# A two-layer graph network on one core: the first stage in another order, with v's copy moved from the vector engine to the scalar engine

## The chip, the core and the metric

The kernel runs on one core of a Trainium2 chip. The metric is the device time of one execution in microseconds (us). TensorE (PE in the profile) multiplies matrices and transposes, VectorE (DVE) and ScalarE (ACT) do elementwise work, reductions and activations, GpSimd (POOL) does elementwise work between tiles in SBUF, and SyncE (SP) issues most of the loads and stores. Each engine has its own queue and runs it strictly in order; engines wait for each other on semaphores.

## What is computed

All tensors are float32. The input x has 64 batches of 128 nodes with 128 features; adj is a 128 x 128 matrix.

```
x = layernorm(x + attention(x, W, adj))        # 4 heads of 32; q, k, v = x @ W
        scores = q k^T / sqrt(32), -inf where adj == 0; softmax; times v
h = relu(adj @ (x @ Wg0 + bg0))
h = relu(adj @ (h @ Wg1 + bg1))
for p in 1..4:                                  # windows of p nodes
    last = LSTM_p over each window of p nodes of h, zero start, last hidden state
    h[:, last node of each window] = last
out = layernorm(x + h)
```

## The kernel before

The program has two stages.

**The first stage** is the attention, the first layernorm and the two graph layers. It works on 16 groups of 4 batches (a tile of 128 x 512). A group g passes through these helpers on TensorE, each followed by a step on another engine that empties its PSUM bank:

- `values(g)` (L517), then `copy_of_v` into v_sb: on VectorE in the kernel before (L1256). `queries(g)` and `keys(g)` (L492, L487 for the first group), then copies on ScalarE (L947, L953).
- `scores(g)` (L460 writes the mask, L469 adds the products) into PSUM banks 0 to 3. VectorE takes the maxima of two pairs of batches (`max_of`, L1233), subtracts them (`shift`, L1239) and so empties the banks; ScalarE takes the exponentials batch by batch (`exps`, L933); VectorE sums them (`sums`, L1248).
- `transposes_of_p(g, b)` for b = 0..3 (L428), copies on ScalarE (`copy_of_pt`, L941), `probs_times_v(g)` (L441), copy on ScalarE (`copy_of_ot`), `attention_rows(g)` (L480), scaling on VectorE (`scaled_attention`, L1271), the residual on POOL, statistics on VectorE (L1281, L1290), scales on POOL, `normalized_x1` on ScalarE (L994).
- `first_layer_y` (L528), a ScalarE copy (L959); `first_layer_h` (L539), a bias on VectorE (L1297) and a relu on ScalarE (L972); `second_layer_y` (L550), a ScalarE copy (L965); `second_layer_h` (L560), a bias on VectorE (L1307) and a relu on ScalarE (L978).

Each engine runs its own list of calls, 16 turns of a loop (`for it in range(TURNS)`), in which each call works on group it minus a lag. The lags say how deep the stage is: in the kernel before, the second layer of group g is multiplied nine turns after its values. After the loop follows a list written out call by call, the tail, in which the last groups are interleaved with the first LSTM steps of the second stage. Banks 4 to 7 are handed round in the order of the table LOOP_USES in the loop and of LAST_USES in the tail: each use waits until the reader of the bank's former use is done (`empty_bank`).

**The second stage** runs the LSTMs on 8 units of 8 batches as 4 pairs. Two chains (c = 0 and 1) alternate: matmuls into four gate banks (`one_token` L592, and `half_hi`, `half_lo`, `inputs`, `begin`, `finish`, L580 and L582), sigmoid and tanh on ScalarE (`gate` L353, `tanh` L361), products on VectorE (`cell_of` L380 and L384, `hidden` L399, `high` L406, `low` L414). Its loop over pairs, and so all that comes behind the tail, is the same in both kernels. The place where the tail ends and this loop begins is called the join below.

A first step of the LSTM on unit c needs only `second_layer_h` of its groups, but its gate banks are those of the first stage: `taken_over(n)` on TensorE waits for the last reader of bank n.

## Time and profile before

| | |
|---|---|
| median of three runs | 474.18 us (474.06 to 474.37) |
| the profiled execution, its own time | 473.87 us |
| its span in the trace | 472.0 us, so 1.87 us lie around the span |
| PE busy | 446.0 us (94%) |
| DVE busy | 400.4 us (85%) |
| ACT busy | 381.1 us (81%) |
| POOL busy | 128.8 us (27%) |

The span is the time from the first to the last instruction in the trace. Busy time is the union of an engine's instructions; instructions of one engine overlap by about 0.1 us where the next one starts, so the time from start to start is a little less than the duration shown. A row of the timeline gives the start, the duration of the merged instructions, the engine, the line and the tiles, and in brackets the engine's idle time ahead of it and what ended it. PEld is TensorE's weight load, which overlaps the matmuls.

### The profile page before, as it was taken

Reading aid. Unit: us, or ns where it says so; the run is one execution under the profiler, and the core shown is the slowest. Engines: PE = TensorE matmul, PEld = TensorE weight load, DVE = VectorE, ACT = ScalarE, POOL = GpSimd, SP = SyncE. Lnnn points to the kernel's source line nnn. Section 1 sums busy time; section 2 is a strip of 40 time slices with the busy share of each in tenths; the row PEclk is TensorE's granted clock in tenths of the full one; section 3 lists DMA queues with packets and bytes.
Section 4 is the critical chain, followed back from the end, with each engine's and each line's share of the span. In section 5 each row is a group of like instructions: output and inputs, shape, how many; then the busy total and the mean of one; then the engine's idle time right before and its main releaser. Section 6 shows DMA issues by size and latency. Waiting matters only on the chain.

```text
span 472.0 us, 10756 instructions
## 1 busy us (share of the span) xinstructions
PE 446.0 (94%) x3840; PEld 379.6 (80%) x3840; DVE 400.4 (85%) x909; ACT 381.1 (81%) x768; POOL 128.8 (27%) x173
## 2 busy tenths in 40 slices
PE   5698999999999999999999999999999999999961
PEld 3577788888888775988997789997689987799951
DVE  1989999999999799767888998879988889988774
ACT  2377898898898899989678788777998788987764
POOL 1358876544554216200000340001320002310004
PEclk9899999999999999999999999999999999999995
DMA  4323332232221110010000001000010001010012
GB/s 124 107 81 114 123 111 72 68 95 87 69 68 46 47 43 5 23 46 1 1 1 1 1 2 44 1 1 22 26 45 1 1 2 44 1 47 1 1 44 90
DMA packets 10851, 20.16 MB, mean 43 GB/s; under 512 B 1584, under 2 KB 2480, under 8 KB 10800
## 3 DMA queue, kind: packets, MB, share of 16 engines
q1 hardware_dynamic: 7632, 15.08, 10.0%
q10 hardware_dynamic: 3168, 4.41, 2.6%
q8 instruction: 31, 0.51, 0.4%
q14 instruction: 20, 0.16, 0.1%
HBM read 11.09 MB, written 4.19 MB: 32 GB/s over the span
## 4 chain that ended last, share of the span: by engine, by line
PE 83%; DVE 10%; issue 2%; ACT 2%; DMA 1%; POOL 0%; ACTq 0%; SPq 0%; DVEq 0%; POOLq 0%
PE psum L580 26%; PE psum L582 18%; PE psum L592 9%; PE psum L428 5%; PE psum L550 3%; PE psum L492 3%; PE psum L560 3%; PE psum L528 3%; PE psum L539 3%; PE psum L441 2%; PE psum L469 2%; PE psum L517 2%; DVE den L1248 2%; DVE pr L1239 2%; DVE mx L1233 2%
## 5 line engine op out<-in xcount | busy, mean ns | idle before, releaser
L353 ACT ACTIVATE k_or_gates<-psum,b_lstm 128x256 f32<-128x256 f32 (+2 forms) x312 | 159.1, 564 | 30.8 <-PE psum L582 19.4
L580 PE MATMUL psum<-h_split,w_hi 128*128 128x256 f32 (+2 forms) x576 | 149.8, 321 | 0.2 <-ACT k_or_gates L353 0.2
L580 PEld LDWEIGHTS psum<-h_split,w_hi 128*128 128x128 f32 x576 | 101.8, 188 | 9.3 <-issue 3.1
L582 PE MATMUL psum<-h_step_split,w_hi 128*128 128x256 f32 (+2 forms) x384 | 101.7, 327 | 1.9 <-DVE h_step_split L406 1.9
L580 PE MATMUL psum<-h_split,w_lo 128*128 128x256 f32 (+2 forms) x288 | 87.0, 306 | 0.0
L582 PEld LDWEIGHTS psum<-h_step_split,w_hi 128*128 128x128 f32 x384 | 66.6, 188 | 8.1 <-DVE h_step_split L406 2.9
L582 PE MATMUL psum<-h_step_split,w_lo 128*128 128x256 f32 (+2 forms) x192 | 58.9, 312 | 0.0
L361 ACT ACTIVATE tanh_c<-cell 128x512 f32<-128x512 f32 (+2 forms) x88 | 45.1, 514 | 16.2 <-DVE cell L384 8.5
L580 PEld LDWEIGHTS psum<-h_split,w_lo 128*128 128x128 f32 x288 | 54.3, 189 | 4.3 <-issue 3.1
L1683 POOL TENSOR_TENSOR h_split<-h_all,h_split 128x512 fp32r<-128x512 f32 x8 | 11.7, 1463 | 157.2 <-DVE h_split L406 157.2
L592 PE MATMUL psum<-h_cols,w_in 128*128 128x512 f32 x96 | 45.9, 593 | 0.0
L941 ACT ACTIVATE pt<-psum 128x512 f32<-128x512 f32 x64 | 34.5, 598 | 13.4 <-PE psum L428 13.3
L933 ACT ACTIVATE pr<-pr 128x512 f32<-128x512 f32 x64 | 36.8, 622 | 3.3 <-DVE pr L1239 3.2
L1248 DVE TENSOR_REDUCE den<-pr 128x8 f32<-128x1024 f32 x32 | 38.4, 1199 | 0.6 <-ACT pr L933 0.6
L1239 DVE TENSOR_TENSOR pr<-psum,mx 128x1024 f32<-128x1024 f32 x32 | 38.7, 1215 | 0.0
L582 PEld LDWEIGHTS psum<-h_step_split,w_lo 128*128 128x128 f32 x192 | 36.2, 188 | 3.0 <-issue 2.2
L1233 DVE TENSOR_REDUCE mx<-psum 128x8 f32<-128x1024 f32 x32 | 37.6, 1214 | 0.0
L428 PE MATMUL psum<-ident,pr 128*128 128x128 f32 x256 | 34.8, 285 | 0.0
L399 DVE TENSOR_TENSOR h_step<-k_or_gates,tanh_c 128x256 f32<-128x256 f32 (+2 forms) x48 | 23.7, 494 | 13.0 <-ACT tanh_c L361 12.5
L380 DVE TENSOR_TENSOR cell<-k_or_gates 128x512 f32<-128x512 f32 (+2 forms) x40 | 27.4, 686 | 7.7 <-ACT k_or_gates L353 6.6
L428 PEld LDWEIGHTS psum<-ident,pr 128*128 128x128 f32 x256 | 29.5, 146 | 2.7 <-issue 0.5
L372 DVE TENSOR_TENSOR fc<-k_or_gates,cell 128x256 f32<-128x256 f32 (+2 forms) x48 | 23.6, 492 | 7.5 <-ACT k_or_gates L353 7.4
(88 smaller groups left out, 827.1 us busy)
## 6 DMA issues: line engine op xcount, KB each, us to landing
xt<-x_cols SPq DMA_DIRECT2D x16, 256.0 KB, 2.7
xr<-x_rows SPq DMA_DIRECT2D x16, 256.0 KB, 3.0
x_rows<-x ACTq DMA_DIRECT2D x16, 256.0 KB, 2.6
out<-out_sb SPq DMA_DIRECT2D x7, 512.0 KB, 2.6
w_raw<-w_ih SPq DMA_DIRECT2D x3, 256.0 KB, 3.4
w_raw<-w_hh SPq DMA_DIRECT2D x3, 256.0 KB, 3.1
out<-out_sb SPq DMA_DIRECT2D x2, 256.0 KB, 2.0
adj_parts<-adj_in_parts SPq DMA_DIRECT2D x1, 256.0 KB, 3.8
```

What stands on the lines that cost most here:

```text
L353: nc.scalar.activation(gates[c][:, GATE[gate], 0:n], psum[:, BANK[c][GATE[gate]], 0:n], ACT.Tanh if gate == "G" else ACT.Sigmoid, bias=b_l ...
L361: nc.scalar.activation(tanh_c[c][:, 0:n], cell[c][:, 0:n], ACT.Tanh).then_inc(tanh_ready[c], 1)
L380: nc.vector.tensor_tensor(cell[c][:, 0:n], gates[c][:, GATE_I, 0:n], gates[c][:, GATE_G, 0:n], ALU.mult).then_inc(cell_ready[c], 1)
L428: mm = nc.tensor.transpose(to[:, h * D:(h + 1) * D], pr[:, g % 2, b, h * D:(h + 1) * D], ident[:])
L580: return nc.tensor.matmul(shaped(bank, slot)[:, batches], weights, h_view(h_split[c][:, x_part], slot)[:, batches], **flags)
L582: return nc.tensor.matmul(bank, weights, h_step_split[c][:, x_part, 0:width(slot)], **flags)
L592: nc.tensor.matmul(psum[:, BANK[c][GATE[gate]], 0:GW], w_in1[:, at:at + D], h2_cols[:, pair_cols(i, c, k)], start=True, stop=True).then_in ...
L933: nc.scalar.activation(pr[:, g % 2, b, :], pr[:, g % 2, b, :], ACT.Exp).then_inc(exp_ready[b], 1)
L941: nc.scalar.activation(pt[:, b, :], bank(f"t{b}", g), ACT.Copy).then_inc(pt_ready[b], 1)
L1233: nc.vector.tensor_reduce(mx[:, pair], scores_of(pair), AX.X, ALU.max).then_inc(max_ready[pair], 1)
L1239: nc.vector.tensor_tensor(pr[:, g % 2, 2 * pair:2 * pair + 2, :].rearrange("p b (h k) -> p h b k", h=HEADS), scores_of(pair), mx[:, pair]. ...
L1248: nc.vector.tensor_reduce(den[:, g % 4, pair * 2 * HEADS:(pair + 1) * 2 * HEADS], pr[:, g % 2, 2 * pair:2 * pair + 2, :].rearrange("p b (h ...
```

## The change

On every engine the loop's calls stand in another order and at other lags, the tail is another list, and the bank tables follow. `copy_of_v` is removed from VectorE and added to ScalarE as one more Copy activation per group, 16 in all. `sums` waits for the later of its two exponentials alone, except in the last two groups, and `inverse_sums` waits for the second pair's sums, which now come last. The numbers of matmuls, activations and vector operations are otherwise the same.

```
-                    attention_rows(it - 4)
-                    first_layer_h(it - 7)
-                    probs_times_v(it - 3)
-                    first_layer_y(it - 6)
-                    values(it)
-                    scores(it - 1)
-                    transposes_of_p(it - 2, 0)
-                    transposes_of_p(it - 2, 1)
-                    transposes_of_p(it - 2, 3)
-                    second_layer_y(it - 8)
-                    transposes_of_p(it - 2, 2)
-                    keys(it)
-                    queries(it)
-                    second_layer_h(it - 9)
+                    scores(it - 2)
+                    transposes_of_p(it - 3, 1)
+                    second_layer_y(it - 7)
+                    transposes_of_p(it - 3, 2)
+                    transposes_of_p(it - 3, 3)
+                    queries(it - 1)
+                    keys(it - 1)
+                    attention_rows(it - 4)
+                    first_layer_h(it - 6)
+                    probs_times_v(it - 3)
+                    values(it)
+                    transposes_of_p(it - 2, 0)
+                    second_layer_h(it - 7)
+                    first_layer_y(it - 5)
...
+                def copy_of_v(g):
+                    if absent(g):
+                        return
+                    act.wait_ge(v_mm, g + 1)
+                    nc.scalar.activation(v_sb[:, g % 4, :], bank("v", g), ACT.Copy).then_inc(v_ready, 1)
...
-                    copy_of_k(it)
-                    copy_of_q(it)
-                    normalized_x1(it - 4)
-                    exps(it - 1, 1)
-                    exps(it - 1, 0)
-                    copy_of_ot(it - 2)
-                    copy_of_y1(it - 5)
-                    store_x1(it - 4)
-                    exps(it - 1, 3)
-                    exps(it - 1, 2)
-                    relu_of_h1(it - 6)
-                    copy_of_pt(it - 1, 0)
-                    copy_of_pt(it - 1, 1)
-                    copy_of_pt(it - 1, 3)
-                    copy_of_y2(it - 7)
-                    copy_of_pt(it - 1, 2)
-                    relu_of_h2(it - 9)
+                    copy_of_v(it)
+                    exps(it - 2, 2)
+                    copy_of_pt(it - 2, 0)
+                    copy_of_y1(it - 5)
+                    exps(it - 2, 3)
+                    store_x1(it - 5)
+                    copy_of_pt(it - 2, 1)
+                    copy_of_y2(it - 6)
+                    copy_of_pt(it - 2, 2)
+                    copy_of_pt(it - 2, 3)
+                    copy_of_q(it)
+                    copy_of_k(it)
+                    normalized_x1(it - 4)
+                    exps(it - 1, 0)
+                    exps(it - 1, 1)
+                    copy_of_ot(it - 2)
+                    relu_of_h1(it - 5)
+                    relu_of_h2(it - 7)
...
-                    for b in (2 * pair, 2 * pair + 1):
-                        dve.wait_ge(exp_ready[b], g + 1)
+                    if g >= groups - 2:
+                        dve.wait_ge(exp_ready[2 * pair], g + 1)
+                    dve.wait_ge(exp_ready[2 * pair + 1], g + 1)
...
-                def copy_of_v(g):
-                    if absent(g):
-                        return
-                    dve.wait_ge(v_mm, g + 1)
-                    nc.vector.tensor_copy(v_sb[:, g % 4, :], bank("v", g)).then_inc(v_ready, 1)
...
-                    dve.wait_ge(den_ready[0], g + 1)
+                    dve.wait_ge(den_ready[1], g + 1)
...
-                    scaled_attention(it - 4)
-                    shift(it - 2, 1)
-                    add_h1_bias(it - 7)
-                    sums(it - 3, 0)
-                    x1_statistics(it - 4)
-                    copy_of_v(it)
-                    inverse_sums(it - 3)
-                    x1_moments(it - 4)
                     sums(it - 2, 1)
-                    max_of(it - 1, 0)
-                    max_of(it - 1, 1)
-                    shift(it - 1, 0)
-                    add_h2_bias(it - 9)
...
+                    x1_statistics(it - 3)
+                    inverse_sums(it - 2)
+                    x1_moments(it - 3)
+                    add_h2_bias(it - 6)
+                    sums(it - 1, 0)
+                    max_of(it, 0)
+                    max_of(it, 1)
+                    shift(it, 0)
+                    scaled_attention(it - 2)
+                    add_h1_bias(it - 4)
+                    shift(it, 1)
```

Three places show how the instructions themselves move.

The first is VectorE from its first v copy on, the first three groups. Before:

```order
L1256 COPY v_sb<-psum 128x512 x2
L1233 TENSOR_REDUCE mx<-psum 128x8 x2
L1239 TENSOR_TENSOR pr<-psum,mx 128x4x2x128 x2
L1256 COPY v_sb<-psum 128x512
L1248 TENSOR_REDUCE den<-pr 128x8
L1233 TENSOR_REDUCE mx<-psum 128x8 x2
L1239 TENSOR_TENSOR pr<-psum,mx 128x4x2x128 x2
L1248 TENSOR_REDUCE den<-pr 128x8
L1256 COPY v_sb<-psum 128x512
L1263 RECIPROCAL rden<-den 128x16
```

The same place on VectorE in the changed kernel, where L1242 is the maximum, L1248 the shift and L1258 the sum:

```order
L1242 TENSOR_REDUCE mx<-psum 128x8 x2
L1248 TENSOR_TENSOR pr<-psum,mx 128x4x2x128 x2
L1258 TENSOR_REDUCE den<-pr 128x8
L1242 TENSOR_REDUCE mx<-psum 128x8 x2
L1248 TENSOR_TENSOR pr<-psum,mx 128x4x2x128 x2
L1258 TENSOR_REDUCE den<-pr 128x8
L1267 RECIPROCAL rden<-den 128x16
L1258 TENSOR_REDUCE den<-pr 128x8
```

The v copies are gone; two of them stood ahead of the first maximum.

The second is TensorE in the turn of the third group's scores (L460, L469; L428 are transposes of probabilities, L441 probabilities times v, L517 values, L492 queries and keys, L480 attention rows). Before:

```order
L441 MATMUL psum<-pt,v_sb 32x128 x16
L517 MATMUL psum<-wq,xt 128x128 x4
L460 MATMUL psum<-mask_bf,ident_bf 32x512 x16
L469 MATMUL psum<-k_or_gates,q_sb 128x128 x16
L428 MATMUL psum<-ident,pr 128x128 x16
L492 MATMUL psum<-x_parts,wqk_parts 128x512 x6
L480 MATMUL psum<-ident,ot 128x128 x4
```

The same turn of TensorE in the changed kernel:

```order
L428 MATMUL psum<-ident,pr 128x128 x4
L460 MATMUL psum<-mask_bf,ident_bf 32x512 x16
L469 MATMUL psum<-k_or_gates,q_sb 128x128 x16
L428 MATMUL psum<-ident,pr 128x128 x12
L492 MATMUL psum<-x_parts,wqk_parts 128x512 x6
L480 MATMUL psum<-ident,ot 128x128 x4
L441 MATMUL psum<-pt,v_sb 32x128 x16
L517 MATMUL psum<-wq,xt 128x128 x4
```

The transposes of batch 0 now stand ahead of the next group's scores and belong to the group whose scores came last; probabilities times v of a group come one scores-turn earlier than before.

The third is ScalarE in the tail, from the last transposed copies on (L353 is a gate, L933 an exponential, L941 a copy of transposed probabilities). Before:

```order
L941 ACTIVATE pt<-psum 128x512
L965 ACTIVATE y<-psum 128x512
L941 ACTIVATE pt<-psum 128x512 x2
L1002 DMA x_rows<-x 128x512
L941 ACTIVATE pt<-psum 128x512
L353 ACT_TABLE_LOAD
L353 ACTIVATE k_or_gates<-psum,b_lstm 128x512
L965 ACTIVATE y<-psum 128x512
```

ScalarE at the corresponding place in the changed kernel:

```order
L933 ACTIVATE pr<-pr 128x512
L353 ACT_TABLE_LOAD
L353 ACTIVATE k_or_gates<-psum,b_lstm 128x512
L978 ACTIVATE h1a<-h1a 128x512
L933 ACT_TABLE_LOAD
L933 ACTIVATE pr<-pr 128x512
L965 ACTIVATE y<-psum 128x512
L933 ACTIVATE pr<-pr 128x512 x2
L941 ACTIVATE pt<-psum 128x512 x2
L353 ACTIVATE k_or_gates<-psum,b_lstm 128x512
```

The first gate of the LSTM now stands among the last exponentials, and the table of functions is loaded between them; a third load follows later in the tail, ahead of the next sigmoid.

## Rows read from the trace of the kernel before

**Rows 1.** Windows: window, length, busy us of each engine (instructions), granted clock, DMA share, GB/s.

```profile
20.00:80.00 60.00, 57.29 (x789) 48.01 (x788) 58.02 (x103) 49.06 (x97) 40.31 (x50) 0.97 0.30 94
80.00:150.00 70.00, 70.00 (x943) 59.85 (x942) 68.82 (x132) 63.39 (x125) 35.32 (x45) 1.00 0.26 77
150.00:200.00 50.00, 49.22 (x429) 37.90 (x424) 41.64 (x90) 46.34 (x85) 16.14 (x26) 1.00 0.09 28
220.00:460.00 240.00, 236.10 (x1477) 207.94 (x1475) 203.79 (x515) 194.12 (x415) 26.45 (x30) 1.00 0.04 14
```

**Rows 2.** Timeline of DVE: the first groups, and one turn around 40 us.

```profile
13.58 1.28 DVE L1256 COPY v_sb<-psum 128x512 f32<-128x512 f32 x2
14.78 2.35 DVE L1233 TENSOR_REDUCE mx<-psum 128x8 f32<-128x1024 f32 x2
...
39.97 2.34 DVE L1233 TENSOR_REDUCE mx<-psum 128x8 f32<-128x1024 f32 x2
42.23 1.21 DVE L1239 TENSOR_TENSOR pr<-psum,mx 128x1024 f32<-128x1024 f32 x1
...
49.15 2.34 DVE L1233 TENSOR_REDUCE mx<-psum 128x8 f32<-128x1024 f32 x2
```

**Rows 3.** Timeline of PE: one full turn, from scores to scores.

```profile
83.70 0.43 PE L460 MATMUL psum<-mask_bf,ident_bf 32*32 32x512 bf16 x16
...
85.17 1.53 PE L428 MATMUL psum<-ident,pr 128*128 128x128 f32 x12
86.53 1.06 PE L550 MATMUL psum<-adjt_sb,h1a 128*128 128x128 f32 x8
87.43 0.60 PE L428 MATMUL psum<-ident,pr 128*128 128x128 f32 x4
87.78 1.64 PE L492 MATMUL psum<-x_parts,wqk_parts 128*128 128x512 f32 x6
89.26 1.02 PE L560 MATMUL psum<-y,wg 128*128 128x512 f32 x2
90.11 0.60 PE L480 MATMUL psum<-ident,ot 128*128 128x128 f32 x4
90.55 1.06 PE L539 MATMUL psum<-wg,y 128*128 128x128 f32 x8
91.53 1.08 PE L441 MATMUL psum<-pt,v_sb 128*32 128x128 f32 x32
92.55 1.16 PE L528 MATMUL psum<-adjt_sb,x 128*128 128x128 f32 x8
93.54 1.06 PE L517 MATMUL psum<-wq,xt 128*128 128x128 f32 x8
94.53 0.43 PE L460 MATMUL psum<-mask_bf,ident_bf 32*32 32x512 bf16 x16
```

**Rows 4.** Timeline of PE: the second group's scores, and the start of the tail.

```profile
19.44 0.44 PE L460 MATMUL psum<-mask_bf,ident_bf 32*32 32x512 bf16 x16 [3.00 <-DVE pr L1239]
...
156.06 0.65 PE L480 MATMUL psum<-ident,ot 128*128 128x128 f32 x4 [0.78 <-DVE h2a L1307]
```

**Rows 5.** Timeline of ACT: parts of a full turn, and of the tail.

```profile
110.26 1.12 ACT L978 ACTIVATE h_cols<-h2a 128x512 f32<-128x512 f32 x1
...
118.36 1.58 ACT L941 ACTIVATE pt<-psum 128x512 f32<-128x512 f32 x3 [0.75 <-PE psum L428]
120.12 0.60 ACT L965 ACTIVATE y<-psum 128x512 f32<-128x512 f32 x1 [0.19 <-PE psum L550]
...
165.95 0.66 ACT L959 ACTIVATE y<-psum 128x512 f32<-128x512 f32 x1
...
175.16 1.28 ACT L353 ACT_TABLE_LOAD   x1
176.46 0.69 ACT L353 ACTIVATE k_or_gates<-psum,b_lstm 128x512 f32<-128x512 f32 x1
...
209.25 1.85 ACT L353 ACTIVATE k_or_gates<-psum,b_lstm 128x512 f32<-128x512 f32 x3 [0.40 <-PE psum L582]
```

More of the change, by code:

```diff
@@ L771, in tensor_program @@
+                half_lo(0, 0, 1, "GO")
+                first_layer_y(15)
+                second_layer_h(13)
+                inputs(0, 0, 3, "I")
+                first_layer_h(15)
+                inputs(0, 0, 3, "G")
+                inputs(1, 0, 3, "I")
+                second_layer_y(14)
+                begin(0, 0, 3, "GI")
                 taken_over(1)
                 inputs(0, 0, 3, "F")
-                second_layer_y(14)
-                finish(0, 0, 3, "GFI")
-                second_layer_h(13)
+                finish(0, 0, 3, "GF")
@@ L776, in tensor_program @@
+                second_layer_h(14)
+                finish(0, 0, 3, "I")
                 inputs(0, 0, 3, "O")
-                begin(1, 0, 3, "I")
+                inputs(1, 0, 3, "G")
                 finish(0, 0, 3, "O")
-                second_layer_h(14)
-                inputs(1, 0, 3, "G")
-                finish(1, 0, 3, "I")
-                begin(1, 0, 3, "G")
                 second_layer_y(15)
-                finish(1, 0, 3, "G")
+                begin(1, 0, 3, "IG")
+                finish(1, 0, 3, "IG")
@@ L1084, in scalar_program @@
-                tanh(0, 0, 1)
-                store_x1(13)
-                relu_of_h2(9)
-                gate(1, 0, 1, "G")
+                exps(15, 2)
+                copy_of_y1(12)
+                exps(15, 0)
+                exps(15, 3)
+                copy_of_pt(15, 1)
+                copy_of_pt(15, 0)
+                gate(1, 0, 0, "G")
+                copy_of_pt(15, 2)
+                copy_of_pt(15, 3)
+                normalized_x1(13)
+                copy_of_y2(11)
+                gate(0, 0, 0, "IG")
@@ L1088, in scalar_program @@
+                store_x1(13)
+                gate(1, 0, 0, "O")
+                copy_of_ot(15)
+                tanh(1, 0, 0)
+                gate(0, 0, 0, "O")
+                gate(1, 0, 1, "IG")
+                relu_of_h1(12)
+                relu_of_h2(9)
+                tanh(0, 0, 0)
+                gate(0, 0, 1, "I")
+                gate(1, 0, 1, "O")
                 copy_of_y1(13)
-                gate(1, 0, 1, "O")
-                copy_of_y2(11)
+                gate(0, 0, 1, "G")
@@ L1103, in scalar_program @@
[L1103 removed]
+                copy_of_y2(13)
+                gate(0, 0, 2, "IGO")
                 copy_of_y1(15)
[L1105 to L1106 removed]
+                tanh(0, 0, 2)
+                gate(1, 0, 2, "GI")
                 relu_of_h1(14)
                 relu_of_h2(11)
[L1109 to L1110 removed]
+                relu_of_h1(15)
+                tanh(1, 0, 2)
+                gate(1, 0, 2, "O")
                 copy_of_y2(14)
+                relu_of_h2(12)
@@ L1395, in vector_program @@
                 scaled_attention(14)
-                add_h2_bias(8)
+                sums(15, 0)
                 sums(15, 1)
+                inverse_sums(15)
+                add_h1_bias(12)
                 x1_statistics(14)
                 dve.wait_ge(pv_mm, groups)
+                cell_of(1, 0, 0)
+                hidden(1, 0, 0)
+                high(1, 0, 0)
+                scaled_attention(15)
                 cell_of(0, 0, 0)
-                cell_of(1, 0, 0)
                 x1_moments(14)
+                add_h2_bias(11)
                 hidden(0, 0, 0)
                 high(0, 0, 0)
-                inverse_sums(15)
-                scaled_attention(15)
-                hidden(1, 0, 0)
-                add_h2_bias(9)
+                cell_of(1, 0, 1)
+                x1_statistics(15)
                 cell_of(0, 0, 1)
-                high(1, 0, 0)
-                x1_statistics(15)
-                add_h2_bias(10)
+                hidden(1, 0, 1)
+                high(1, 0, 1)
+                add_h1_bias(13)
+                low(1, 0, 1)
                 x1_moments(15)
```

230 lines of the change are left out of this document (90 added, 140 removed), and 12 rows, old and new, of the table LAST_USES.

## The prediction

> **What bounds the kernel now.** I read the busy time by stretch first [rows 1]. From 20 to 80 us VectorE is busy 58.0 of 60 us and TensorE 57.3, from 80 to 150 us TensorE 70.0 of 70 us, and from 220 to 460 us, in the LSTMs that the change leaves alone, TensorE 236.1 of 240 us. So TensorE's amount of work sets the time from about 80 us on, and what it loses before that is never won back.
>
> The timeline of TensorE gives its full turn: 10.83 us from scores to scores (83.70 to 94.53) without a gap [rows 3]. From start to start its parts take: scores with mask 1.47, transposes of one group 1.36 + 0.35 = 1.7, second-layer y 0.90, queries and keys 1.48, second-layer h 0.85, attention rows 0.44, first-layer h 0.98, probabilities times v 1.02, first-layer y 0.99, values 0.99. The change makes none of these more or fewer.
>
> The early turns lack the late parts, so TensorE has less to do in them, and VectorE sets their length: 9.18 us between the maxima of two groups (39.97 to 49.15) [rows 2]. One of its operations of 1024 columns takes 1.13 from start to start, and two v copies ahead of the first maximum take 1.20, so one is 0.60 [rows 2]. TensorE even stands still for 3.0 us at 19.44, waiting for a shift [rows 4].
>
> **What the change removes early.** Two things come together.
>
> First, v's copies leave VectorE: the first maximum no longer has two ahead of it (14.78 becomes about 13.7, because scores of group 0 are done then) and an early turn costs 9.18 - 0.60 = 8.58 us. Second, the pipeline is shallower. Counted from a group's scores, first-layer y comes 3 turns later instead of 5, first-layer h 4 instead of 6, the second layer 5 instead of 7 and 8. Full turns of TensorE therefore begin with the sixth group's scores, and the work that now fills the early turns was in the tail before.
>
> I laid the first turns, from these durations and the new lists:
>
> - Maxima of group 0 start at 13.75, its second shift ends at 18.3; scores of group 1 take 18.45 to 19.95, so maxima of group 1 start at 20.05 (21.74 before).
> - Between the first and second group TensorE must finish transposes, queries, keys, probabilities times v and values before the next scores: maxima at 28.0 rather than at the 27.0 that VectorE would allow.
> - Then two turns at VectorE's 8.6 (with attention scaling and statistics): 36.6 and 45.2. Scores of group 4 begin at 42.1.
> - From there TensorE needs 1.47 + 1.7 + 1.48 + 0.44 + 0.98 + 1.02 + 0.99 + 0.99 = 9.1 and the shift that the next scores wait for ends at 50.9: scores of group 5 start at 51.2.
>
> From group 5 on every turn is full: 10.83 us. VectorE needs 9.18 + 0.60 + 0.60 (the two biases) - 0.60 (v) = 9.8 of it. ScalarE had gaps of 0.75 and 0.19 in it before [rows 5], so 9.9 are used; a copy costs about 0.5 from start to start (three in 1.58 us with overlap, [rows 5]), so 10.4 are used now (10.5 if it costs the 0.60 that such a copy lasts, 9.9 if it fell into the gaps). It is hidden by TensorE's 10.83 as long as that much is left; what is queued behind it are an exponential and the copies that free banks, and its own reader comes a turn later. I walked each bank and each releasing copy once round the new ring and found the closest one 1.1 us ahead of its user (second-layer y behind the copy of batch 0's transposes). The waits of `sums` and `inverse_sums` cost nothing: each sum's later exponential is the one kept. SP and POOL split and load x as before in the same order; a load of x is issued when queries and keys two groups back are done and is now needed most of a turn later, so it stays hidden.
>
> The scores of group 14, with which the new tail begins, start at 51.2 + 9 x 10.83 = 148.7. The old tail's first TensorE instruction stands at 156.06 after a wait of 0.78, that is 155.3 in TensorE's own work [rows 4]. The two tails hold almost the same work. The new one has one more scores (1.47), three more transposes (1.3) and one more queries and keys (1.48), and lacks one each of second-layer y (0.90), first-layer h (0.98) and first-layer y (0.99) and two second-layer h (1.7): 0.3 less. Gain up to the join, if TensorE never waits: 155.3 - 148.7 + 0.3 + 0.8 = **7.7 us**.
>
> **What it adds in the tail.** There ScalarE is nearly full: 46.3 of 50 us from 150 to 200 [rows 1]. Its tail list runs from 165.95 to the gates of `gate(0, 0, 3, "FGI")` at 209.25 [rows 5], 43.3 us, of which some 3 are idle (it idled 3.7 us in the 50 from 150 to 200, [rows 1]). Against it the new list has 2 exponentials and 4 transposed copies more (3.0), a second-layer copy and a first relu fewer (-1.0), two of the second relus fewer (-2.0, at 1.12 less the overlap, [rows 5]), and two table loads more. One load took 1.28 and pushed the next gate by 1.30 (175.16 to 176.46) [rows 5]: 2.6. Sum +2.6, and one relu and a copy that stood behind that gate now stand ahead of it, +1.4. ScalarE gets to this list at 148.7 + 10.5 = 159.2 (its last copies and relus of the loop end 10.5 behind the tail's first scores), 6.8 earlier. Without any wait it would reach that gate at 159.2 + 40.3 + 4.0 = 203.5.
>
> Walking both lists through the tail, I find one wait that counts. The transposes of batch 0 of group 15 need an exponential that now stands behind a sigmoid gate, a relu and two table loads. TensorE is ready for them 21.3 us into the tail and gets them at 23.3: **2.0 us lost**, and 0.4 us at the last attention rows. Behind them, on TensorE, stand the other transposes, the LSTM's first gates and probabilities times v, and VectorE's first cell waits for the last of these. Walked on through the tail, with ScalarE's own 1.3 us of waits for matmuls, the gate of 209.25 comes at 204.8, 4.4 earlier; TensorE then has about 0.6 us less left than before up to the join. By this path 5.0, by TensorE's sum 7.7 - 2.4 = 5.3. I take **5.0 us**.
>
> The Trainium skill ("ScalarE: Activation LUTs", *What ACT_TABLE_LOAD costs*) puts a switch at 2.66 us, because a drain of 1.38 comes with the load. This trace does not agree, as the gate started 1.30 after its load. By that rule the two more loads would cost 5.3 us of ScalarE instead of 2.6, and the gain would be about 2.3.
>
> **The sum.** Behind the join nothing differs and TensorE is full, so the gain stays: 473.87 - 5.0 = 468.9 for the profiled execution; the median of the runs is 0.3 above it, so **469.2 us**. The hand-laid schedule has no small waits in it beyond those named; the unknown is how many there are. Bounds: from below none at all and no loss in the tail, 7.7 us; from above a quarter of a microsecond in each of ten full turns (2.5 us) and 2.6 for tables that cost twice their load, together 5.1, which leaves nothing.
>
> **Rivals.**
>
> *ScalarE hides everything* (10%): TensorE loses nothing in the tail. For it: the LSTM's gates come early and give TensorE other work. Against: it runs in order, and the transposes stand ahead of that work. 474.2 - 7.7 = 466.5.
>
> *A switch of tables costs twice its load* (20%): ScalarE has to run dry around a load, so each of the two more switches takes 1.3 us on top of its 1.3 [rows 5], on the chain through the last exponentials. Then 474.2 - 5.0 + 2.6 = 471.8. For it: ScalarE is 93% busy there and TensorE waits for just these exponentials. Against: the one switch in the trace shows only 1.30. This is what the Trainium skill's rule above would do.
>
> *No difference* (6%): the early gain is spent in ScalarE's tail altogether: 473.8. It needs another 5 us of waits there; the old tail had about 3 us of idle ScalarE in 43.
>
> *ScalarE becomes the bound of the full turn* (9%), the case on the other side: the v copy stands first in its turn, before an exponential and the copies that free banks. If ScalarE's turn with its waits passes 10.83, each of the ten full turns grows. It has 0.4 us to spare; the gain of 5.0 is gone when a turn takes 11.33, that is 0.9 us more than my count of 10.4. At 11.5 the time is 474.2 - 5.0 + 6.7 = 475.9. Against it: before, the old order already left 0.94 us of gaps.
>
> *The forecast* (55%): 468 to 470.3.
>
> **Range and chances.** A measurement of this kernel tells about 0.2%, 0.95 us, from no change. Faster by more than that are the forecast and the first two rivals, 85%, less a little of the second: 84%; within it 7%; slower 9%. The range that leaves out about 2 in 10 runs from 466.4 to 472.8.
>
> **What would show it.** Scores of group 5 near 51 us; TensorE's turns at 10.83 from there and no gap in them; scores of group 14 near 148.7; ScalarE's gaps in a full turn near 0.4; three table loads in the tail at 1.3 each; a TensorE wait of about 2 us for an exponential ahead of group 15's batch 0; the join 5 us earlier and the rest unchanged. The prediction is wrong if full turns show repeated waits, if the first turns keep 9 us, or if a table load costs more than its own 1.3 us.

## The result, and the profile after

| | before | after |
|---|---|---|
| median (20 runs each) | 474.0 us (472.84 to 474.4) | 475.09 us (473.08 to 477.82) |
| ratio to before, 95% interval | | 1.0033 [1.0017, 1.0049] |
| profiled execution | 473.87 us, span 472.0 | 475.29 us, span 473.5 |

The change makes the kernel slower by 0.33%. The forecast of 469.2 us missed by 5.9 us, with the sign wrong and the time outside the range. The runs of after also spread over 4.7 us, those of before over 1.6. Below, *before* and *after* stand for the two kernels and their profiled executions.

The first line of the page of after gives each engine's busy time, its share of the span and its instructions.

```profile
PE 447.2 (94%) x3840; PEld 379.5 (80%) x3840; DVE 391.7 (83%) x893; ACT 390.7 (83%) x786; POOL 128.3 (27%) x173
```

The copy of v went where it was sent: VectorE has 8.7 us less than before, ScalarE 9.6 more. The windows of after, in the columns of [rows 1]:

```profile
20.00:80.00 60.00, 58.51 (x828) 49.22 (x829) 58.21 (x102) 54.36 (x106) 42.34 (x51) 1.00 0.34 107
80.00:150.00 70.00, 70.00 (x903) 59.98 (x902) 64.18 (x120) 66.93 (x130) 34.06 (x44) 1.00 0.23 70
150.00:200.00 50.00, 47.09 (x442) 35.18 (x441) 41.25 (x92) 46.32 (x85) 17.44 (x28) 1.00 0.12 38
```

Full turns are full, as before. TensorE now stands still in the tail: 2.9 of the 50 us from 150 to 200, where it lost 0.8 in [rows 1]. The start shows a second loss. TensorE's timeline of after (start, time, line, tiles; in brackets the idle time ahead and who ended it):

```profile
4.89 2.05 PE L517 MATMUL psum<-wq,xt 128*128 128x128 f32 x8 [4.89 <-DMA xt<-x_cols]
7.62 3.78 PE L487 MATMUL psum<-xt,wq 128*128 128x512 f32 x4 [0.69 <-ACT v_sb L959]
12.09 2.07 PE L517 MATMUL psum<-wq,xt 128*128 128x128 f32 x8 [0.69 <-ACT k_or_gates L953]
...
15.12 0.66 PE L460 MATMUL psum<-mask_bf,ident_bf 32*32 32x512 bf16 x16 [0.54 <-DVE bias L1225]
15.71 2.09 PE L469 MATMUL psum<-k_or_gates,q_sb 32*128 32x128 f32 x32
...
20.66 1.16 PE L517 MATMUL psum<-wq,xt 128*128 128x128 f32 x8 [0.69 <-ACT k_or_gates L953]
...
55.60 0.43 PE L460 MATMUL psum<-mask_bf,ident_bf 32*32 32x512 bf16 x16
66.42 0.43 PE L460 MATMUL psum<-mask_bf,ident_bf 32*32 32x512 bf16 x16
...
152.98 0.43 PE L460 MATMUL psum<-mask_bf,ident_bf 32*32 32x512 bf16 x16
```

The same start in the kernel before:

```profile
6.64 3.62 PE L487 MATMUL psum<-xt,wq 128*128 128x512 f32 x4
10.05 1.30 PE L517 MATMUL psum<-wq,xt 128*128 128x128 f32 x8
...
12.12 0.44 PE L460 MATMUL psum<-mask_bf,ident_bf 32*32 32x512 bf16 x16 [0.54 <-DVE bias L1216]
12.49 1.17 PE L469 MATMUL psum<-k_or_gates,q_sb 32*128 32x128 f32 x32
```

Two things are new.

**Three waits of 0.69 us**, each for a ScalarE copy. The bank table goes round by group and call and does not close up where a call is absent (`absent`) in the first turns. So values(0) and queries(0) got one bank, keys(0) and values(1) another, keys(1) and values(2) a third, and the second of each pair waits until the first is copied out. The forecast walked the ring in full turns only, where none of these meet.

**A late clock.** The same 16 mask matmuls take 0.66 us in after and 0.44 before, the products of scores 2.09 and 1.17. I read this as the lower of TensorE's two clock levels (1.2 GHz). The trace's clock record has the rise to 2.4 GHz at 19.03 us in after and at 10.56 in before.

So scores of group 0 start 3.0 us later than before, and those of group 14 at 152.98 instead of the 148.7 of the forecast. From there, the tail on TensorE:

```profile
174.11 1.13 PE L550 MATMUL psum<-adjt_sb,h1a 128*128 128x128 f32 x8 [0.21 <-ACT h1a L978]
177.06 1.06 PE L428 MATMUL psum<-ident,pr 128*128 128x128 f32 x8 [1.82 <-ACT pr L933]
...
196.60 1.16 PE L528 MATMUL psum<-adjt_sb,x 128*128 128x128 f32 x8 [0.75 <-DVE h1a L1301]
...
226.18 0.42 PE L580 MATMUL psum<-h_split,w_hi 128*128 128x336 f32 x1 [1.04 <-ACT k_or_gates L353]
```

and on ScalarE, with its queue (ACTq, where it issues transfers):

```profile
171.46 1.28 ACT L353 ACT_TABLE_LOAD   x1
172.76 0.69 ACT L353 ACTIVATE k_or_gates<-psum,b_lstm 128x512 f32<-128x512 f32 x1
173.34 0.62 ACT L978 ACTIVATE h1a<-h1a 128x512 f32<-128x512 f32 x1
173.98 1.28 ACT L933 ACT_TABLE_LOAD   x1
175.28 0.63 ACT L933 ACTIVATE pr<-pr 128x512 f32<-128x512 f32 x1
...
182.08 1.28 ACT L353 ACT_TABLE_LOAD   x1
183.37 1.84 ACT L353 ACTIVATE k_or_gates<-psum,b_lstm 128x512 f32<-128x512 f32 x3
...
222.82 0.47 ACTq L1008 DMA_DIRECT2D x_rows<-x  x1
...
225.58 1.40 ACT L353 ACTIVATE k_or_gates<-psum,b_lstm 128x336 f32<-128x336 f32 x3 [2.00 <-DMA x_rows<-x]
```

The wait of 1.82 for the exponential behind two table loads is the one forecast. The last row is a third new thing: a gate at the join waits 2.00 us for a store to land, and TensorE waits 1.04 for the gate. The store of x1 of group 15 is issued at 222.82 by ScalarE, and `phase1_over` stands right behind it. The chain that ended last runs through it:

```profile
222.82 2.61 DMA x_rows<-x
...
226.18 4.03 PE psum L580 x24
```

The books of the profiled execution, each against the forecast: scores of group 14 are 4.3 us late (152.98 - 148.7); TensorE's waits in the tail, taken from matmul to matmul (the long one is 1.98 so, 1.82 in the row), come to 3.7 us where I had 2.4, so 1.3; and set against the same matmuls, counted back from the end, after is 0.4 us behind before ahead of the join and 1.7 behind past it, so the join costs 1.3. Forecast -5.0, plus 4.3 + 1.3 + 1.3, is +1.9; measured is 475.29 - 473.87 = +1.4. The 0.5 between them is not accounted for.

**Why the runs spread.** Two clock events differ between runs of after: the first rise comes early (near 11 us) or late (near 19), and in the tail the clock falls back to its lower level for a stretch or does not. The mean granted clock of a run counts the fall but not a late rise, because nothing is recorded ahead of the rise (see the last section). By this mean and the time, after's 20 runs sort into four groups:

| | no fall in the tail | a fall in the tail |
|---|---|---|
| early rise | 4 runs, 473.1 to 473.6 us | 6 runs, 474.4 to 474.9 us |
| late rise | 3 runs, 475.3 to 475.9 us | 7 runs, 476.5 to 477.8 us |

Two profiles anchor the table: the one above (475.29, late and no fall) and the one of after_again below (474.75, early and a fall). The other places are my reading. Between the groups' medians (473.31, 474.74, 475.35, 477.43) a fall costs 1.4 to 2.1 us and a late rise 2.0 to 2.7. So a difference of medians depends on how many runs fell into each group, and where it matters, like runs are compared below.

### The profile page after: what moved, and what is told of

The parts are those of the page before. It is cut to its first block, busy times and chain, and to the rows that moved or that the text cites. A ratio compares the mean times of both kernels' runs of the same rounds, so it can differ in the third digit from the quotient of the medians.

```text
span 473.5 us, 10730 instructions
## 1 busy us (share of the span) xinstructions
PE 447.2 (94%) x3840; PEld 379.5 (80%) x3840; DVE 391.7 (83%) x893; ACT 390.7 (83%) x786; POOL 128.3 (27%) x173
## 4 chain that ended last, share of the span: by engine, by line
PE 85%; ACT 7%; DVE 3%; issue 1%; POOL 1%; DMA 1%; ACTq 0%; SPq 0%; POOLq 0%
PE psum L580 26%; PE psum L582 18%; PE psum L592 7%; PE psum L428 6%; PE psum L492 4%; PE psum L469 4%; PE psum L517 3%; PE psum L441 3%; PE psum L550 3%; PE psum L528 3%; PE psum L539 2%; PE psum L560 2%; ACT k_or_gates L353 1%; PE psum L460 1%; PE psum L666 1%
## 5 line engine op out<-in xcount | busy, mean ns | idle before, releaser
L353 ACT ACTIVATE k_or_gates<-psum,b_lstm 128x256 f32<-128x256 f32 (+2 forms) x312 | 158.6, 562 | 32.4 <-PE psum L582 19.6
L580 PE MATMUL psum<-h_split,w_hi 128*128 128x256 f32 (+2 forms) x576 | 148.2, 319 | 1.0 <-ACT k_or_gates L353 1.0
L1258 DVE TENSOR_REDUCE den<-pr 128x8 f32<-128x1024 f32 x32 | 38.5, 1206 | 1.6 <-ACT pr L933 1.5
L1242 DVE TENSOR_REDUCE mx<-psum 128x8 f32<-128x1024 f32 x32 | 37.6, 1216 | 2.5 <-PE psum L469 2.5
L941 ACT ACTIVATE pt<-psum 128x512 f32<-128x512 f32 x64 | 35.8, 594 | 4.6 <-PE psum L428 4.2
L933 ACT ACTIVATE pr<-pr 128x512 f32<-128x512 f32 x64 | 38.2, 621 | 0.8 <-DVE pr L1248 0.8
L1248 DVE TENSOR_TENSOR pr<-psum,mx 128x1024 f32<-128x1024 f32 x32 | 38.7, 1215 | 0.0
L428 PE MATMUL psum<-ident,pr 128*128 128x128 f32 x256 | 36.1, 276 | 2.5 <-ACT pr L933 2.4
L1638 POOL TENSOR_TENSOR x_parts<-xt,ones 128x512 fp32r<-128x512 f32 x15 | 19.1, 1274 | 55.7 <-PE psum L492 44.8
L428 PEld LDWEIGHTS psum<-ident,pr 128*128 128x128 f32 x256 | 28.6, 141 | 5.9 <-ACT y L965 2.3
```

The source lines that it names most:

```text
L353: nc.scalar.activation(gates[c][:, GATE[gate], 0:n], psum[:, BANK[c][GATE[gate]], 0:n], ACT.Tanh if gate == "G" else ACT.Sigmoid, bias=b_l ...
L428: mm = nc.tensor.transpose(to[:, h * D:(h + 1) * D], pr[:, g % 2, b, h * D:(h + 1) * D], ident[:])
L580: return nc.tensor.matmul(shaped(bank, slot)[:, batches], weights, h_view(h_split[c][:, x_part], slot)[:, batches], **flags)
L933: nc.scalar.activation(pr[:, g % 2, b, :], pr[:, g % 2, b, :], ACT.Exp).then_inc(exp_ready[b], 1)
L941: nc.scalar.activation(pt[:, b, :], bank(f"t{b}", g), ACT.Copy).then_inc(pt_ready[b], 1)
L1242: nc.vector.tensor_reduce(mx[:, pair], scores_of(pair), AX.X, ALU.max).then_inc(max_ready[pair], 1)
```

## The experiments

Theory A: the start, the table loads in the tail and the store at the join take back a gain that is otherwise as forecast. Theory B: the gain was never there, because ScalarE, with one more copy in each turn, or the new order itself, costs it.

**e1_start: the first banks spread.** After, with other banks for the first uses:

```
+FIRST_USES = {("v", 0): 7, ("q", 0): 5, ("k", 0): 6, ("v", 1): 4, ("q", 1): 7, ("k", 1): 5, ("v", 2): 6, ("t0", 0): 4}
-    take(use, it - lag, GB + (it + n) % GB)
+    take(use, it - lag, FIRST_USES.get((use, it - lag), GB + (it + n) % GB))
```

> The changed kernel with the first eight uses of PSUM banks 4 to 7 spread out, so that queries and keys of group 0 and values of group 1 no longer wait for a copy out of the bank that they share with a former use; nothing else moves. Theory A (the start: these three waits, 0.7 us each, and the slow TensorE clock that lasts to 19 us with them cost the changed kernel most of its gain): scores of group 0 start near 12.2 us instead of 15.1, scores of group 14 near 149 to 150 instead of 153.0, and the time falls by 3 to 4 us against the changed kernel, to 471 to 472. Rival B (the loss is in the tail, where ScalarE is the bound; TensorE's earlier start is absorbed by waits there): the time falls by less than 1 us. Rival C (the clock rises late by itself, not because of the waits): scores of group 0 come only 1 to 2 us earlier and are still slow.

Measured: 472.16 us (6 runs), 0.9964 [0.9951, 0.9977] of before: 2.9 less than after, just short of the 3 to 4 that theory A expected. TensorE's timeline of e1_start:

```profile
7.03 2.92 PE L488 MATMUL psum<-xt,wq 128*128 128x512 f32 x4
...
11.60 0.44 PE L461 MATMUL psum<-mask_bf,ident_bf 32*32 32x512 bf16 x16 [0.54 <-DVE bias L1226]
...
50.99 0.43 PE L461 MATMUL psum<-mask_bf,ident_bf 32*32 32x512 bf16 x16
...
148.37 0.43 PE L461 MATMUL psum<-mask_bf,ident_bf 32*32 32x512 bf16 x16
```

The three waits are gone, the clock rises at 9.1 us, and the hand-laid schedule comes out at its end: scores of group 5 at 50.99 (forecast 51.2) and of group 14 at 148.37 (148.7).

**e2_gate: two table loads fewer.** After, with the first LSTM gate behind the last exponential:

```
                 exps(15, 1)
-                gate(1, 0, 0, "I")
...
                 exps(15, 3)
+                gate(1, 0, 0, "I")
                 copy_of_pt(15, 1)
```

> The changed kernel with the first sigmoid gate of the tail moved on ScalarE behind the last four exponentials, which takes two of the three table loads of the tail out. Theory A (start): the wait of 2.0 us ahead of group 15's transposes shrinks to nearly nothing, and the time falls by 1.5 to 2.6 us, to about 473. Rival B (tail): the same sign but more, 3 us or more, since ScalarE's backlog at the join (a wait of 1.0 us at 226 us) goes too. Rival D (the wait moves on to the next gate): no change within 0.5 us.

Measured: 470.95 us (7 runs), 0.9947 [0.9928, 0.9965]: 4.1 less than after. By its number this is what rival B (the tail) expected, but the 4.1 mixes the groups of the table above. The clock rose early in its profile (10.34 us; scores of group 14 at 150.17). Five of its runs took 470.2 to 471.0 us and two 473.0 and 473.2, none with a mean clock below 0.988. Its five short runs (median 470.76) against after's four with an early rise and no fall (473.31) give 2.6 us: that is what the loads and their wait cost where the clock stays up.

**e3_both: e1 and e2 together.**

> Both edits on the changed kernel: first banks spread out and the gate behind the exponentials. Theory A: the two gains add, 5 to 6 us below the changed kernel, 469.5 to 470.5, which is about what was predicted for the change. Rival B: no more than the gate alone gives. If the tail's waits on ScalarE grow when TensorE arrives 3 to 4 us earlier, the sum is 2 us short of the two alone.

Measured: 468.72 us (4 runs), 0.9887 [0.9872, 0.9902], 6.4 below after where theory A expected 5 to 6. The forecast was 469.2. From e1_start, with the same start, moving the gate gives 3.4 us (3.7 between the two profiles), not the 2.0 of the forecast's wait. The trace of e1_start shows where the rest is. Its TensorE waits up to 221 us sum to 3.7, those of e3_both to 1.3, so 2.3 before rounding; and after the wait of 1.82 that ended at 172.45 the clock fell to the lower level, from 172.90 to 176.40, with TensorE busy throughout, which costs half of the 3.5, 1.7 us. e3_both waits 0.47 longer at the join than e1_start (1.50 against 1.03). 2.3 + 1.7 - 0.5 = 3.5. The window of e1_start with the lower clock in it (TensorE busy, ..., granted clock):

```profile
150.00:180.00 30.00, 27.97 (x258) 21.02 (x262) 23.65 (x47) 26.56 (x49) 6.95 (x12) 0.94 0.13 41
```

Of the six profiles in which TensorE waits 1.8 us there, three show such a stretch; of the eight others none. By the mean granted clock (0.984 or 0.985) 13 of after's 20 runs had it.

**e4_v_act: v's copy alone.** Before, with its copy of v on ScalarE (one ahead of its loop, then in each turn) and off VectorE:

```
+                copy_of_v(0)
...
                     relu_of_h1(it - 6)
+                    copy_of_v(it + 1)
                     copy_of_pt(it - 1, 0)
...
-                    copy_of_v(it)
```

> The kernel before with one part of the change alone: v's copy moved from VectorE to ScalarE (values of group 0 ahead of ScalarE's loop, then group it + 1 behind the first relu), order and bank tables as before. Theory A (VectorE set the length of the early turns): the early turns shorten from 9.18 towards 8.6 us and the first maximum starts about 1 us earlier; TensorE was full from 80 us on, so the gain is what it saves before that, 2 to 4 us: 470 to 472. Rival (ScalarE is as full as VectorE in the early turns, or the copy delays the relu that the second layer waits for): within 1 us of the kernel before.

Measured: 469.54 us (6 runs), 0.9915 [0.99, 0.9929]. The old order with only the copy moved is 4.1 us faster than before and 5.5 faster than after. VectorE's maxima in e4_v_act:

```profile
13.96 2.36 DVE L1241 TENSOR_REDUCE mx<-psum 128x8 f32<-128x1024 f32 x2 [0.20 <-PE psum L469]
...
37.09 2.35 DVE L1241 TENSOR_REDUCE mx<-psum 128x8 f32<-128x1024 f32 x2
...
45.69 2.34 DVE L1241 TENSOR_REDUCE mx<-psum 128x8 f32<-128x1024 f32 x2
```

An early turn takes 8.60 us instead of the 9.18 of [rows 2], the first maximum comes 0.8 earlier, and scores of group 14 start at 144.48 where before has 148.69: 4.2 us, and the time keeps 4.1 of them. Theory B's ScalarE part falls.

Not all of the 4.2 is VectorE's time. Between the maxima of groups 1 and 2 before takes 8.89 us (21.74 to 30.63) and e4_v_act 7.35, 1.54 less, of which a v copy explains 0.60. There before's clock is low from 20.8 to 24.2 us, and VectorE waits for TensorE's values:

```profile
28.79 0.69 DVE L1256 COPY v_sb<-psum 128x512 f32<-128x512 f32 x1 [1.32 <-PE psum L517]
```

The profile of e4_v_act has no fall. So about 0.9 us of its gain (1.54 - 0.60, an estimate) is the missing fall. TensorE's wait ahead of it is 3.00 us in before and 2.10 in e4_v_act; whether the shorter wait spared the fall was not tested.

**e5_v_dve: the order alone.** e1_start with v's copy off ScalarE and back on VectorE, two ahead of the loop and then last in each turn:

```
-                    copy_of_v(it)
...
+                copy_of_v(0)
+                copy_of_v(1)
...
                     shift(it, 1)
+                    copy_of_v(it + 2)
```

> The changed kernel with the first banks spread out (as in the run with that edit alone), and with v's copy put back on VectorE, as its last call in each turn; everything else in the changed order. Compare it with that run, 472.2. Theory A: turns before TensorE is full grow by 0.6 us each, five of them, and two copies stand ahead of the first maximum again (1.2 us): 3 to 4 us slower, 475 to 476. Rival (ScalarE is what matters, in the tail above all, and is relieved now): same time or faster.

Measured: 474.96 us (12 runs), 1.0028 [1.0015, 1.0041]: 2.8 slower than e1_start. The new order with its start mended, but with its tail, gains nothing on its own; it is 1.3 us slower than before. So the half of theory B that blames the order is not refuted here, only by e7_all below. These runs too come in two groups, seven at 473.7 to 475.1 and five at 475.8 to 476.5; the five have the lowest mean clocks (0.981 or 0.982).

**e6_collide: the start waits in the old order.** Before, with three first uses on one bank:

```
+FIRST_USES = {("k", 0): 6, ("q", 0): 6, ("v", 1): 6}
```

> The kernel before with keys and queries of group 0 and values of group 1 put on one PSUM bank, so that the second and third of them each wait for a ScalarE copy, as two of them do in the changed kernel; nothing else changes. Theory A: TensorE's clock rises late, scores of group 0 start about 3 us later (15 instead of 12.1), and the time rises by 2 to 3.5 us, to 476 to 477.5, with a wider spread of runs. Rival C (the waits cost only themselves): two waits of 0.7, so up to 1.5 us. Rival (VectorE, which copies v there, hides it): no change.

Measured: 473.58 us (12 runs, six of them at 472.6 to 473.0, four at 475.5 to 476.0), 1.0004 [0.9987, 1.0022]. TensorE's timeline of e6_collide:

```profile
9.62 1.13 PE L488 MATMUL psum<-xt,wq 128*128 128x512 f32 x2 [0.69 <-ACT k_or_gates L954]
11.43 1.16 PE L518 MATMUL psum<-wq,xt 128*128 128x128 f32 x8 [0.69 <-ACT q_sb L948]
...
13.35 0.44 PE L461 MATMUL psum<-mask_bf,ident_bf 32*32 32x512 bf16 x16 [0.54 <-DVE bias L1217]
```

This is a miss for theory A as I had it. Both waits are there, and scores of group 0 come 1.2 us later, but those of group 1 only 0.5, because TensorE stood still there for VectorE anyway, 3.00 us in before [rows 4] and 2.55 here. The clock was up by 9.3 us, and the median does not move. So in the old order such waits are mostly hidden, and the run cannot say what they cost in the new one.

What it has is spread, and its profile is one of the four long runs (475.83). Scores of groups 1 and 2 in e6_collide, and those of group 2 in before:

```profile
19.91 0.66 PE L461 MATMUL psum<-mask_bf,ident_bf 32*32 32x512 bf16 x16 [2.55 <-DVE pr L1240]
...
30.52 0.43 PE L461 MATMUL psum<-mask_bf,ident_bf 32*32 32x512 bf16 x16
```

```profile
28.68 0.43 PE L460 MATMUL psum<-mask_bf,ident_bf 32*32 32x512 bf16 x16
```

The turn between them takes 10.6 us against 9.2 in before: the clock was low from 19.6 to 26.4 us, twice as long as in before. One other long run has the same low mean clock (475.58, 0.982); two have a high one (475.52 and 476.0, 0.991), as a late rise would leave it. No profile shows these two.

**after_again: one more look at after.** The kernel unchanged, to see whether the late clock is its own.

> The changed kernel as it is, one more look at when TensorE's clock rises. Theory F: near 19 us again in about one look of two (the time then near 477), else near 10 us (then near 473.5). A rise near 10 us with a time above 476 would speak against it.

Measured: 474.75 us (one run). TensorE's timeline of after_again:

```profile
12.07 1.16 PE L518 MATMUL psum<-wq,xt 128*128 128x128 f32 x8 [0.69 <-ACT k_or_gates L954]
...
13.99 0.44 PE L461 MATMUL psum<-mask_bf,ident_bf 32*32 32x512 bf16 x16 [0.54 <-DVE bias L1226]
```

The waits are the same, but the clock rose at 11.24 us, and scores of group 14 start at 150.72, 2.3 earlier than in the first profile. The time is only 0.5 lower; here the clock fell after the wait in the tail (175.1 to 178.5), which it had not done there. So both clock events belong to some executions of after and not to others.

**e7_all: e3 and earlier stores.** ScalarE's two last stores of x1, which stood just ahead of `phase1_over`, moved forward:

```
                 copy_of_y1(15)
+                store_x1(14)
+                store_x1(15)
...
                 gate(1, 0, 3, "F")
-                store_x1(14)
...
                 tanh(1, 0, 3)
-                store_x1(15)
                 phase1_over(act)
```

> The changed kernel with three edits: first banks spread out, the first gate behind the last exponentials, and the stores of x1 of groups 14 and 15 issued some 15 us earlier on ScalarE's queue, behind the last y1 copy. Theory E: ScalarE's queue waits at the join until the store of group 15 has landed (2.6 us after its issue at 222.8 in the changed kernel), which held TensorE for 1.0 to 1.7 us; with the store early that wait goes and the time falls by 1.2 to 1.7 us against the run with both other edits (468.7), to about 467.3. Rival: TensorE waits there for a gate that is late anyway, and the gain is under 0.5 us.

Measured: 467.99 us (4 runs), 0.9877 [0.9864, 0.989], 0.7 less than e3_both, where 1.2 to 1.7 were expected; the runs of the two overlap (467.4 to 468.4 and 468.1 to 468.9). TensorE has no wait at the join any more; e3_both had this one:

```profile
219.60 0.43 PE L581 MATMUL psum<-h_split,w_hi 128*128 128x336 f32 x1 [1.50 <-ACT k_or_gates L354]
```

**e8_stores: the stores alone, on after.**

> The changed kernel with only the two last stores of x1 issued earlier. Theory E: TensorE's wait of 1.0 us at 226.2 and ScalarE's of 2.0 at 225.6 go, and the time falls by 1.0 to 1.4 us, to about 473.8. Rival: hidden behind the other waits of the tail, no change.

Measured: 474.1 us (12 runs, 472.38 to 476.75), 1.002 [0.9998, 1.0042]: 1.0 less than after, less than either's spread. Like runs agree on it: three at 472.4 to 472.5 with a mean clock of 0.988 against after's 473.31, four at 473.7 to 474.4 (0.985) against 474.74, and five at 476.4 to 476.8 against 477.43, that is 0.8 to 1.0 each time. Its profile has the late clock (20.77 us) and the fall in the tail, and no wait at the join.

**e11_after_warm: other work for TensorE ahead of the first transfer.** After, with nine matmuls on zeros while x is still on its way:

```
+                nc.vector.memset(warm[:], 0.0).then_inc(warm_set, 1)
...
+                pe.wait_ge(warm_set, 1)
+                for _ in range(9):
+                    nc.tensor.matmul(psum[:, 3, :], warm[:, 0:D], warm[:], start=True, stop=True)
                 pe.wait_ge(wq_in, 16)
```

> The changed kernel with nine bf16 matmuls of 512 columns on zeros ahead of TensorE's first wait, so that it is at work from about 1 us on instead of from 4.9; the three waits for shared banks stay. Theory F (beside the waits themselves the changed kernel loses 2.8 us in those executions in which TensorE's clock rises only near 19 to 20 us, and that is what spreads its runs from 473 to 478): the clock rises before 10 us, scores of group 0 start near 12 to 13 us, the runs above 476 vanish, and the median falls by 2 to 3 us to about 472.5. Rival (the late clock is a chance of the execution that nothing at the start changes): spread and median as they are.

Measured: 471.34 us (6 runs, 470.95 to 472.74), 0.9961 [0.9947, 0.9975]: 3.75 less than after, and the spread is down to 1.8 us. TensorE's timeline of e11_after_warm:

```profile
1.19 4.02 PE L678 MATMUL psum<-warm 128*128 128x512 bf16 x9 [1.19 <-DVE warm L1219]
...
7.34 1.98 PE L489 MATMUL psum<-xt,wq 128*128 128x512 f32 x4 [0.69 <-ACT v_sb L964]
10.02 1.16 PE L519 MATMUL psum<-wq,xt 128*128 128x128 f32 x8 [0.69 <-ACT k_or_gates L958]
...
11.94 0.44 PE L462 MATMUL psum<-mask_bf,ident_bf 32*32 32x512 bf16 x16 [0.54 <-DVE bias L1231]
...
15.75 1.16 PE L519 MATMUL psum<-wq,xt 128*128 128x128 f32 x8 [0.69 <-ACT k_or_gates L958]
```

This run parts the two halves of the start. All three waits of 0.69 are still there, but the clock rose at 6.03, scores of group 14 start at 148.66, and no run is above 472.74. So the late clock can be taken away with the waits in place. That the start is as good as e1_start's (148.37) does not make the waits free, since e1_start's clock rose 3.1 us later. With the nine matmuls in both, e9_warm below has scores of group 1 at 16.56 and this run at 18.34: the three waits cost 1.8 us. after_again and e1_start, both without the matmuls and with an early rise, give 2.3 (150.72 and 148.37).

**e9_warm and e10_v_warm: the same nine matmuls on e7_all and on e4_v_act.**

> The fastest kernel so far (the changed order with banks spread out, the gate behind the exponentials, the stores early; 468.0) with the same nine matmuls ahead. Theory F: the first projections run at the full clock, scores of group 0 start 1.5 to 2 us earlier (near 10 instead of 11.9), and the time falls by 1 to 2 us, to 466 to 467. Rival: the first scores wait for VectorE's set-up, behind the loads that end at 7.6 us, and nothing is gained.

> The kernel before with v's copy on ScalarE (469.5) and the same nine matmuls ahead. Same expectations: 1 to 2 us faster, 467.5 to 468.5, or nothing. It also tells whether the changed order is worth anything once v's copy is moved: if this is within 1 us of the run with all three edits and the warm start, it is worth little.

Measured: e9_warm 466.21 us (5 runs), 0.9845 [0.9832, 0.9858], the fastest kernel here, 7.6 below before beside it (473.76), with 466 to 467 expected; e10_v_warm 468.11 us (4 runs), 0.9887 [0.9874, 0.99], with 467.5 to 468.5 expected. The matmuls are worth 1.8 us on e7_all, 1.4 on e4_v_act and 3.75 on after. The new order with its faults mended is 1.5 us better than the old one with the same copy (467.99 against 469.54), and 1.9 with the matmuls in both.

## Why the prediction was wrong, by its own steps

- **The start: failed.** The step took scores of group 0 at the time of before and walked the ring of banks only in full turns, so it put nothing on the first uses. They collide in three waits, which cost 1.8 to 2.3 us, and TensorE's clock came late in about half the runs, which costs 2.0 to 2.7 more. In the profile both together cost 4.3 us up to scores of group 14; e1_start gives 2.9 back in the median, e11_after_warm 3.75. This is the larger part of the miss.
- **The early turns: right in the main.** VectorE's early turn took 8.6 us (39.89 to 48.49), as laid out, and with the banks spread the sixth group's scores stand at 50.99 for 51.2. That the two agree within 0.2 us is partly luck: in e1_start the maxima of group 2 start at 26.69 where 28.0 was laid out, and those of group 4 at 43.90 for 45.2, but scores of group 5 come 9.3 us behind those of group 4, not 9.1. The move of v's copy carries the gain: 4.1 us on the old order (about 0.9 of it by a fall of the clock that its profile lacks), 2.8 on the new.
- **Full turns at 10.83 and hidden copies on ScalarE: right.** 55.60, 66.42, ..., 152.98 are nine turns of 10.82 without a gap, and ScalarE idles 3.07 us in the 70 from 80 to 150, about 0.5 in a turn, where 0.4 was forecast. The rival *ScalarE becomes the bound* did not happen, though the sign it was to account for did.
- **TensorE's 7.7 us up to the join: its first part, scores of group 14 at 148.7, came only with a mended start (148.37 in e1_start).** The comparison of the two tails (0.3 us) was not measured.
- **The tail's 2.4 us: place right, size right only while the clock stays up.** The wait for group 15's batch 0 was forecast at 2.0 and is 1.82 in the profile's row. Moving the gate that causes it gives 2.6 us between like runs, but 3.4 to 4.1 in the medians. Missed were y of the first layer waiting 0.75 for a bias on VectorE (0.23 once the gate is moved), and the clock that falls in about half the executions with that wait and costs 1.4 us or more.
- **A table load at its own 1.3 us: right.** Gate and exponential start 1.30, 1.30 and 1.29 us behind the start of the three loads. The Trainium skill ("ScalarE: Activation LUTs", *What ACT_TABLE_LOAD costs*) would have 2.66; no load here shows it, so that rival fell too. The loads cost more by what waited for them.
- **"Behind the join nothing differs": failed.** Nothing behind it differs, but the gates at it waited for a store that the new list issues just ahead of `phase1_over`. The forecast followed the loads of SP and POOL and not ScalarE's two last stores. It cost 0.7 us by e7_all against e3_both and 0.8 to 1.0 by e8_stores.

The three faults together: e7_all is 7.1 us below after and 1.2 below the forecast, which had counted 2.4 us of waits in the tail that e7_all has mostly lost. Against a forecast without them (474.2 - 7.7 = 466.5) it is 1.5 above. So the gain was there, and the change as made spent it in three places outside the steady turns. None of the prediction's own signs of being wrong (waits in full turns, first turns of 9 us, a load above 1.3 us) came: all three looked at places that were right.

**Open:** whether the three waits cause the late rise. It came at 19 to 21 us in two of the four profiles that have them with nothing ahead of them, and in none of the other ten, but e6_collide, with two such waits in the old order, did not show it in its one profile. By their times, 17 of the 40 runs of after, after_again, e2_gate and e8_stores had it, and none of the 14 of e1_start, e3_both and e7_all, whose first banks are spread; this speaks for the waits, but it shows no mechanism. Nor is it shown why the clock falls in the tail in three of six executions with the same wait.

## What to carry to other kernels

Walk an order through its first and last turns with the tables that it will really have there, bank by bank: a ring that is free of conflicts in full turns can meet itself where calls are absent. Where the chain passes a wait of a microsecond or two on TensorE, allow for the clock, and look at every transfer that an engine's list issues just ahead of a point that waits for it. When one change holds two, cost them apart: here the move of one copy carried the gain and the order that came with it hid it. And where the runs of a kernel come in groups, compare group with group before a difference of medians is put down to a cause.

## What the runs showed of the hardware

TensorE's clock was at its lower level for the first 19 to 21 us in some executions and up at 4 to 11 us in others. after and after_again are the same program, and show the rise at 19.03 and at 11.24 us. The Trainium skill ("TensorE: Matmul & The Clock Gate", *What's actually happening*) says that one and the same kernel measured 6, 11 or 14 slow matmuls at its start from run to run, and the traces agree that it varies. Nine matmuls on zeros in the time of the first transfer (1.19 to 5.2 us) moved the rise to 6.03 and the time by 3.75 us of 475.

The granted clock in the windows reads 1.00 for the stretch from 10 to 18.5 us in after, although it holds no record of the clock yet and the matmuls take 1.5 to 1.8 times as long as at the upper level (0.66 for 0.44, 2.09 for 1.17). At the start of a program the durations of like matmuls tell the level, the column does not.

A fall of the clock early in the kernel cost about as much here as one in the tail. e9_warm's profile has one from 17.6 to 21.0 us, e7_all's, with the same order, banks and tail, none. Scores of groups 1 and 2 in e9_warm, then in e7_all:

```profile
16.56 0.43 PE L463 MATMUL psum<-mask_bf,ident_bf 32*32 32x512 bf16 x16
...
25.09 0.43 PE L463 MATMUL psum<-mask_bf,ident_bf 32*32 32x512 bf16 x16
```

```profile
18.33 0.43 PE L461 MATMUL psum<-mask_bf,ident_bf 32*32 32x512 bf16 x16
...
25.31 0.43 PE L461 MATMUL psum<-mask_bf,ident_bf 32*32 32x512 bf16 x16
```

The turn takes 8.53 us with the fall and 6.98 without. The profiled run of e9_warm is also its slowest, 467.64 us with a mean clock of 0.984, where the four others took 466.1 to 466.2 with 0.988 or 0.989. So the 1.5 us are not won back, and the nine matmuls that brought an early rise did not keep the clock from falling once later.
